# Top-k cross-attention stage of a PixArt block: side work moved between engines and steps, and a reordered opening

**Profiler page.** How to read it: one execution, slowest core, us unless ns; L and a number is a source line. 1 busy time by engine, 2 the same in 40 slices (tenths; PEclk the granted TensorE clock), 3 DMA queues, 4 the chain that set the end, 5 groups by cost and what they waited for, 6 DMA issues and landing times.

```text
span 627.9 us, 15415 instructions
## 1 busy us (share of the span) xinstructions
PE 510.5 (81%) x6557; PEld 375.6 (60%) x6557; DVE 466.8 (74%) x1123; ACT 279.7 (45%) x511; POOL 89.0 (14%) x137
## 2 busy tenths in 40 slices
PE   1767888779788888888977888898989888888886
PEld 1553456456456555655655665576667767776774
DVE  2544999989979999979989999987355456455520
ACT  1263334243335453435335355655366555644542
POOL 7013600110000210000120321301111201000000
PEclk9875879976969988968969888989799999999995
DMA  8000000000000000000000000000000000000000
GB/s 246 10 2 0 2 2 2 1 1 3 1 1 2 2 2 1 3 1 1 3 1 1 1 2 3 1 2 2 1 1 2 7 7 6 2 6 6 6 6 4
DMA packets 5022, 5.51 MB, mean 9 GB/s; under 512 B 502, under 2 KB 4124, under 8 KB 4956
## 3 DMA queue, kind: packets, MB, share of 16 engines
q1 hardware_dynamic: 4392, 3.42, 2.0%
q0 software_dynamic: 240, 0.85, 0.4%
q10 hardware_dynamic: 324, 0.27, 0.2%
HBM read 4.02 MB, written 0.52 MB: 7 GB/s over the span
## 4 chain that ended last, share of the span: by engine, by line
DVE 40%; PE 26%; issue 23%; ACT 8%; POOL 2%; DMA 1%; SPq 0%; POOLq 0%; DVEq 0%; ACTq 0%
DVE s L789 10%; DVE top_c L785 9%; DVE top L792 8%; DVE s L795 8%; PE wide L1043 6%; ACT pT L574 2%; PE wide L1085 2%; PE bank L1133 2%; PE wide L1076 2%; PE bank L1120 1%; PE bank L922 1%; DVE early L745 1%; PE wide L1072 1%; DVE early L743 1%; DMA x<-in_x 1%
## 5 line engine op out<-in xcount | busy, mean ns | idle before, releaser
L574 ACT ACTIVATE pT<-wide 128x1024 f32<-128x1024 f32 x128 | 130.9, 1023 | 128.8 <-PE wide L1085 128.8
L802 DVE TENSOR_REDUCE top_l<-wide 128x1 f32<-128x512 f32 x128 | 82.5, 686 | 73.9 <-PE wide L1043 73.7
L1043 PE MATMUL wide<-kc_m,qc_z 32*128 32x512 f32 x256 | 99.4, 751 | 11.6 <-DVE s L789 9.4
L785 DVE MAX8 top_c<-wide 128x8 f32<-128x512 f32 x128 | 82.4, 686 | 24.2 <-PE wide L1043 24.2
L1043 PE MATMUL wide<-early,qc_z 32*128 32x512 f32 x256 | 77.0, 652 | 19.4 <-ACT pT L574 19.3
L1085 PE MATMUL wide<-q_aug,kc_m 32*128 32x128 f32 x1024 | 86.8, 313 | 0.0
L789 DVE MATCH_REPLACE8 s<-top_c,wide 128x512 f32<-128x512 f32 x128 | 86.2, 681 | 0.0
L795 DVE MATCH_REPLACE8 s<-top,s 128x512 bf16<-128x512 f32 x128 | 85.6, 677 | 0.0
L792 DVE MAX8 top<-s 128x8 f32<-128x512 f32 x128 | 81.7, 681 | 0.0
L1085 PE MATMUL wide<-q_aug,early 32*128 32x128 f32 x1024 | 77.2, 291 | 1.8 <-ACT pT L574 1.8
L1085 PEld LDWEIGHTS wide<-q_aug,kc_m 32*128 32x128 f32 x1024 | 72.5, 210 | 0.0
(11 more groups left out here) (190 smaller groups left out, 746.3 us busy)
## 6 DMA issues: line engine op xcount, KB each, us to landing
w_cond<-in_L_xcond_w_ada POOLq DMA_DIRECT2D x1, 576.0 KB, 5.3
w_m<-in_L_xcond_w_m SPq DMA_DIRECT2D x1, 512.0 KB, 5.1
x<-in_x SPq DMA_DIRECT2D x1, 256.0 KB, 5.4
w_m<-in_L_xcond_w_m SPq DMA_DIRECT2D x1, 256.0 KB, 5.2
out<-x SPq DMA_DIRECT2D x4, 64.0 KB, 2.1
x<-in_x SPq DMA_DIRECT2D x1, 192.0 KB, 6.2
w_qkv<-in_L_xcond_w_qkv ACTq DMA_DIRECT2D x1, 192.0 KB, 6.3
out<-x SPq DMA_DIRECT2D x4, 48.0 KB, 1.5
```

Of the source, the lines that this page charges most:

```text
L574: s_.activation(pT[:, (u // 2) % 2, u % 2, :], wide[1][:], ACT.Exp, scale=SCALE).then_inc(expd, 1)
L785: v.max(top_c[:, jj, rows], bank[j]).then_inc(mx, 1)
L802: v.tensor_reduce(top_l[:, jj, at:at + 1], bank[j], AX_X, ALU.max).then_inc(mx, 1)
L1043: mm(bank[j], q[rows], k[rows], start=True, stop=True).then_inc(sc_mm, 1)
```

**Timings so far.**

| | before |
|---|---|
| time, median of 3 runs (lowest to highest) | 631.97 us (630.77 to 636.60) |
| the profiled execution: its own time, its span | 629.63 us, 627.9 us |
| TensorE, matmuls: busy | 510.5 us (81%) |
| VectorE: busy | 466.8 us (74%) |
| ScalarE: busy | 279.7 us (45%) |
| GpSimd: busy | 89.0 us (14%) |
| from 60 to 340 us (280 us): VectorE, TensorE, ScalarE, GpSimd busy | 261.9, 234.3, 113.1, 32.2 us |
| from 430 to 570 us (140 us): VectorE, TensorE, ScalarE, GpSimd busy | 73.5, 122.0, 75.9, 14.4 us |
| granted TensorE clock, 0 to 60, 60 to 130, 200 to 270, 500 to 570 us | 0.79, 0.84, 0.95, 1.00 |

**Computes.**

```python
x = x + g_msa * self_attn(ln(x) * (1 + sc_msa) + sh_msa)     # 16 heads of 8, windows of 64, rolled by 32
x = x + g_mca * topk_cross(ln(x) * (1 + sc_mca) + sh_mca, ctx)
x = x + g_mlp * (silu(u[..., :512]) * u[..., 512:] @ w_m2 + b_m2)    # u = h @ w_m1 + b_m1
x = x + softmax(q1 @ k1.T / sqrt(8)) @ v1 @ Wp + bp          # q1, k1, v1 from ada_ln(x), ada_ln(ctx)

# topk_cross, for each head and query, over 512 keys:
top_s, top_i = jax.lax.top_k(q @ k.T / sqrt(8), 16)
o = softmax(top_s) @ v[top_i]
```

**Modification.** In the top-k steps, self-attention's scores are copied out by ScalarE; VectorE takes the window maxima from the copy, GpSimd subtracts them. ScalarE also copies out the outputs of self-attention, of its projection, of the cross-attention's projection, the MLP's second half and its result; GpSimd then normalises, multiplies and adds. VectorE's remaining small operations stand between the two halves of a search or at other step numbers, and most side work moves by one to three steps. Self-attention's turned tiles get bank 7 to themselves. In the opening, matmuls on constants run first; the context's first quarter is loaded and turned ahead of the projection; the gate and bias rows come after the self scores; VectorE normalises for the first cross-attention; a first score waits for the query copies that it reads.

```diff
@@ GpSimd
+            def soft_self(b, r):
+                groups = e_self[:, r, :].rearrange("p (g k) -> p g k", k=WIN)
+                pool.wait_ge(S_max, 4 * b + r + 1)
+                g.tensor_tensor(groups, groups, mx_self[:, r, 0:8].unsqueeze(2).broadcast_to([P, 8, WIN]),
+                                ALU.subtract).then_inc(S_sub, 1)
+            def norm_self(b):
+                pool.wait_ge(S_rd, b + 1)
+                g.tensor_tensor(o_self.rearrange("p (g d) -> p g d", d=D), o_acc[:, :, 0:D],
+                                rd_self.unsqueeze(2).broadcast_to([P, 2 * H, D]), ALU.mult).then_inc(S_norm, 1)
+            def added(tau):
+                pool.wait_ge(y_out, tau + 1)
+                pool.wait_ge(xp_set[1], tau // 2 + 1)
+                g.tensor_tensor(x[:, tau, :], y_tile[:, tau % 2, :], xp[:, tau, :], ALU.add).then_inc(x_new, 1)
...
                 g.tensor_tensor(a_mlp[:, kk, :], a_mlp[:, kk, :], e_mlp[:, kk, :], ALU.mult).then_inc(M_g, 1)
+                pool.wait_ge(M_g, i + 1)
+                pool.wait_ge(M_b, i + 1)
+                g.tensor_tensor(h_mlp[:, kk, :], h_mlp[:, kk, :], a_mlp[:, kk, :], ALU.mult).then_inc(M_h, 1)
@@ ScalarE
+            def scores_out(b, r):
+                act.wait_ge(S_mm, 4 * b + r + 1)
+                s_.activation(e_self[:, r, :], s_bank(b, r), ACT.Copy).then_inc(S_out, 1)
...
-            rstd("A", 2)
-            rstd("A", 3)
             rstd("B", 0)
             modulated("B", 0, bank[6][:, 0:L])
             q_cross(0)
             values_out("c", 0)
+            rstd("A", 2)
+            rstd("A", 3)
...
+                s_.activation(h_mlp[:, kk, :], bank[7][:, L:2 * L], ACT.Identity,
+                              bias=col(b1 + 4 + kk)).then_inc(M_b, 1)
@@ VectorE
             stats("B", 0)
+            dve.wait_ge(ln["B"]["rs"], 1)
+            for t in (0, 1):
+                v.tensor_scalar(xn["B"][:, 0, t, :], x[:, t, :], mv["B"][:, t, 0:1], rs["B"][:, t:t + 1],
+                                ALU.subtract, ALU.mult).then_inc(ln["B"]["xn"], 1)
...
                     v.match_replace(s1[:, j, :], top_c[:, jj, rows], bank[j], TAKEN).then_inc(mr, 1)
+                if u // PER_B < B - 1 and 3 <= u % PER_B <= 6:
+                    window_max(u // PER_B + 1, u % PER_B - 3)
+                if u // PER_B < B - 1 and u % PER_B == 9:
+                    inverse_self(u // PER_B + 1)
+                if tail(u, 0) is not None:
+                    o_reciprocal(tail(u, 0))
                 for j in (0, 1):
                     dve.wait_ge(mr, n + j + 1)
                     v.max(top2[:, j, :], s1[:, j, :]).then_inc(mx2, 1)
...
-            def mlp_hidden(b, kk):
-                v.scalar_tensor_tensor(h_mlp[:, kk, :], bank[7][:, L:2 * L], col(b1 + 4 + kk), a_mlp[:, kk, :], ALU.add,
-                                       ALU.mult).then_inc(M_h, 1)
-            def added_mlp(b):
...
@@ TensorE
+            pe.wait_ge(warm_set, 2)
+            for _ in range(14):
+                mm(bank[0], ones_b[:], low_b[:], start=True, stop=True)
             pe.wait_ge(ident_set, 2)
             pe.wait_ge(vec_in, N_VEC)
             t_.transpose(bank[7][:, 0:NVEC], vecs[:], ident[0:NVEC, 0:NVEC]).then_inc(cols_T, 1)
-            turn_tiles("A", 0, bank[4])
+            for _ in range(4):
+                mm(bank[0], ones_b[:], low_b[:], start=True, stop=True)
...
             last.then_inc(mods_mm, 1)
+            turn_tiles("A", 0, bank[4])
...
-                    pe.wait_ge(S_pT, 4 * b + r)
+                    pe.wait_ge(S_out, 4 * (b - 1) + r)
...
-                    last = t_.transpose(s_bank(b, r)[:, i * P:(i + 1) * P], e_self[:, r, i * P:(i + 1) * P], ident[:])
+                    last = t_.transpose(turn_bank(b, r)[:, i * P:(i + 1) * P], e_self[:, r, i * P:(i + 1) * P], ident[:])
...
-            gate_rows(0, bank[6])
-            pe.wait_ge(diag_set, 8)
-            mm(bank[5], ones_f[:], ob_diag.rearrange("p g n -> p (g n)"), start=True, stop=True).then_inc(rows_mm, 1)
+            context_T("c", 0)
             project(0)
             project_v(0)
             for r in range(RG):
                 scores_self(0, r)
+            gate_rows(0, bank[6])
+            mm(bank[5], ones_f[:], ob_diag.rearrange("p g n -> p (g n)"), start=True, stop=True).then_inc(rows_mm, 1)
...
+                if u in (0, 2, 4, 6):
+                    pe.wait_ge(qc_set, u // 2 + 1)
...
+                if b < B - 1 and 3 <= k <= 6:
+                    scores_self(b + 1, k - 3)
                 if u % 2 == 0 and 2 <= u <= 2 * NPAIR:
                     augment(u // 2 - 1)
-                if b < B - 1 and 4 <= k <= 7:
-                    turn_self(b + 1, k - 4)
                 if weighted_quad(u) is not None:
                     weighted(weighted_quad(u))
+                if b < B - 1 and 5 <= k <= 8:
+                    turn_self(b + 1, k - 5)
```

More of the change, by code:

```diff
@@ L137, in pixart_kernel @@
         rd_self = early[:, 6976:7008]
+        o_acc = early[:, 7008:7296].rearrange("p (g e) -> p g e", e=DV)
+        y_self = early[:, 7296:7552].rearrange("p (t n) -> p t n", t=2)
+        oT_self = early[:, 7552:7808]
         kl_m = early[:, 0:8192].rearrange("p (i j n) -> p i j n", i=B, j=JJ)
@@ L226, in tail, with gathered_tile, turn_bank, mlp_up_at @@
         def tail(u, at):
-            tau, k = divmod(u - at - 12, 8)
+            tau, k = divmod(u - (13, 0, 15, 17)[at], 8)
             if k == 0 and 0 <= tau < NT:
                 return tau
-            tau, k = divmod(u - at - 14, 8)
+            tau, k = divmod(u - (14, 0, 16, 17)[at], 8)
             return tau if k == 0 and NT <= tau < 2 * NT else None
+        def gathered_tile(u):
+            tau, k = divmod(u - 11, 8)
+            if k == 0 and 0 <= tau < NT:
+                return tau
+            tau, k = divmod(u - 14, 8)
+            return tau if k == 0 and NT <= tau < 2 * NT else None
+        def turn_bank(b, r):
+            return bank[r] if b == 0 else bank[7]
+        def mlp_up_at(u):
+            b, k = divmod(u - 14 - PER_B, PER_B)
+            return (b, k) if 0 <= b < B and k < 4 else None
+        def mlp_down_at(u):
+            b, k = divmod(u - 19 - PER_B, PER_B)
+            return b if 0 <= b < B and k == 0 else None
         def aug_bank(i):
@@ L248, in vs_bank @@
         def vs_bank(b):
-            return bank[7] if b == 0 else bank[6]
+            return bank[5] if b == 0 else bank[6]
         def kv_bank(s):
@@ L372, in o_normed, with added_self, added_mlp @@
                                 ALU.mult).then_inc(o_norm, 1)
+            def soft_self(b, r):
[7 more added lines that the diff above has]
+                                rd_self.unsqueeze(2).broadcast_to([P, 2 * H, D]), ALU.mult).then_inc(S_norm, 1)
+            def added_self(b):
+                pool.wait_ge(A_yout, b)
+                pool.wait_ge(xp_set[0], b + 1)
+                g.tensor_tensor(x[:, 2 * b:2 * b + 2, :], y_self, xp[:, 2 * b:2 * b + 2, :],
+                                ALU.add).then_inc(A_x, 1)
+            def added(tau):
+                pool.wait_ge(y_out, tau + 1)
+                pool.wait_ge(xp_set[1], tau // 2 + 1)
+                g.tensor_tensor(x[:, tau, :], y_tile[:, tau % 2, :], xp[:, tau, :], ALU.add).then_inc(x_new, 1)
+            def added_mlp(b):
+                pool.wait_ge(M_yout, b + 1)
+                pool.wait_ge(xp_set[2], b + 1)
+                g.tensor_tensor(x[:, 2 * b:2 * b + 2, :], y_mlp[:], xp[:, 2 * b:2 * b + 2, :],
+                                ALU.add).then_inc(C_x, 1)
             g.memset(ones_f[:], 1.0).then_inc(diag_set, 1)
@@ L397, in mlp_gated @@
                 g.tensor_tensor(a_mlp[:, kk, :], a_mlp[:, kk, :], e_mlp[:, kk, :], ALU.mult).then_inc(M_g, 1)
+                pool.wait_ge(M_g, i + 1)
+                pool.wait_ge(M_b, i + 1)
+                g.tensor_tensor(h_mlp[:, kk, :], h_mlp[:, kk, :], a_mlp[:, kk, :], ALU.mult).then_inc(M_h, 1)
             for u in range(STEPS):
                 b, k = divmod(u, PER_B)
+                if b < B - 1 and 3 <= k <= 6:
+                    soft_self(b + 1, k - 3)
                 if tail(u, 0) is not None:
                     o_normed(tail(u, 0))
+                if tail(u, 3) is not None and tail(u, 3) < NT:
+                    added(tail(u, 3))
                 if b == 0:
@@ L405, in _ @@
                         gated(k)
-                    if k == 4:
-                        pool.wait_ge(late_in, 16 * 8)
+                    if k == 8:
+                        pool.wait_ge(late_in, 16 * 7)
                         for i in range(B):
                             gated_weights(i, 1)
-                    if k == 6:
-                        for i in range(B):
-                            gated_weights(i, 2)
+                    if k in (10, 13, 14, 15):
+                        gated_weights(max(0, k - 12), 2)
                 if b < 2 and k == 1:
@@ L415, in _ @@
                 if b < B - 1:
```

(177 more changed lines are left out.)

76 lines of the change are left out of this document (33 added, 43 removed).

**Outcome.** New time over old: 0.928, so faster.

| | before | after |
|---|---|---|
| time, median | 631.37 us (628.62 to 636.60, 4 runs) | 587.85 us (581.96 to 589.24, 4 runs) |
| ratio, 95% interval | | 0.928 (0.920 to 0.937) |
| span of the profiled execution | 627.9 us | 587.4 us |
| opening, up to the first search | 55.7 us | 49.0 us |
| steps 0 to 63, top-k | 374.3 us | 348.9 us |

The kernel is faster by 43.5 us; the two profiled executions differ by 40.5 us, and the table cuts that up by the starts of VectorE's first instruction in steps 0, 64, 80 and 127.

What follows compares the result with a forecast made beforehand. VectorE was taken to set the pace from 55.7 to about 430 us, with the last stage bound elsewhere. From 632 us, 16 us for the top-k stage and 7 us for the opening were subtracted: 609 us, between 597 and 622.

Steps and rivals of the forecast that it cites:

- VectorE's work that leaves the top-k steps: Top-k stage: twelve subtractions (8.3 us), nine MLP products (4.1 us), fourteen additions and normalisations (about 5 us) leave VectorE: 17 us.
- the waits: Top-k stage: 3 us of VectorE's waits for scores come back, 4 us go to new waits.
- VectorE's waits for scores: Top-k stage: 15.2 us before, some from self-attention steps where TensorE waits for that step's exponential; 3 us come back.
- new waits in mid-search: Top-k stage: window maximum and reciprocals now stand in the middle of a search, costing 4 us.
- the turned tiles of self-attention: Self-attention steps: tiles turned a step later, in a bank of their own, to get back 3 us of waits.
- The slower outcome: 28 steps with self-attention or MLP work: relay holds up TensorE 1.3 us each, 36 us against 23, 645 us; slower: 0.05.
- the last stage keeps its time: From 430 us on: the last stage is bound elsewhere, so its time does not change.
- The opening: Before the first search: moved rows, earlier modulation, fewer query-copy waits and normalising on VectorE give 6 to 8, say 7 us.
- the moved rows: Opening: gate and bias rows, between modulation and projection from 20.92 to 24.07 us, move behind the self scores: 3 us.
- the earlier modulation: Opening: modulation, 5.55 us of small matmuls, may start earlier and run sooner: 2 us.

Runs made afterwards that it cites:

- the late copy alone: Changed kernel with the weighed values copied out by ScalarE and turned back by TensorE in one step, self-attention's exponential and turned tiles left as changed: 597.72 us.

**Why the prediction was too careful.**

The change took the kernel from 631.4 to 587.9 us; the prediction was 609 us, with 597 to 622 us as its range. The direction was right, and so was the size of VectorE's work that leaves the top-k steps; two other terms were not: the top-k steps gave 25.5 us where 16 were counted, and what lies behind them 8.3 us where nothing was.

**The main cause: in the top-k steps, which give 25.5 of the 40.5 us, VectorE's arithmetic and the order of the side work share the gain evenly.** With all that arithmetic put back on VectorE, and everything else as changed, the kernel took 603.5 us, 15.6 us more than the changed one. Its top-k steps took 361.6 us, against 374.3 us before and 348.9 us after: 12.7 us come from the arithmetic and 12.7 us from the copies and the order, at a VectorE busy time as before. The prediction counted 17 us of VectorE's work out of the stage, and it was 18.0 us (353.85 to 335.86 us busy). How much of such work reaches the end differed: with the twelve subtractions alone back the kernel took 598.2 us, VectorE's busy time in the stage had risen by 9.0 us and the stage by 9.3 us, but with all of it back by 16.9 and 12.7 us.

**The step that failed first: the waits.** The prediction got 3 us of VectorE's waits for scores back, and took 4 us off for new waits in mid-search: 1 us lost in all. The second half was near: the waits other than for scores rose by 5.4 us (4.6 to 10.0 us). The first was four times too small: the waits for scores fell by 12.2 us (15.2 to 3.0 us). VectorE's idle time in the top-k steps fell by 7.4 us (20.5 to 13.0 us), and by 11.6 us with the arithmetic back on VectorE (to 8.9 us). What was missed is that TensorE, whose program runs in order, had stood for more side results than the turned tiles of self-attention that the prediction named (12.0 us). Its largest such wait, 13.6 us for ScalarE's copy of the weighed values, is gone because the copy is now made two steps ahead of its use. Putting copy and use back into one step brought 14.5 us of that wait back and cost 9.9 us (597.7 us), 5.3 us of it in the top-k steps. The Trainium skill, "TensorE: Matmul & The Clock Gate", section "Part 3: Packing small matmuls — row/col tiling", says that matmuls start and end strictly in program order. The trace of the kernel before agrees: a score whose bank was free at 172.8 us was written only from 180.1 us, behind a matmul that had stood 2.1 us for the copy, and VectorE then stood 2.1 us for the score. The turned tiles' own bank, on which the prediction relied, is worth nothing that shows: 587.3 us with the shared bank. The slower outcome that the prediction priced at 36 us, TensorE held up by the relay between the three other engines, did not come: none of TensorE's waits in the changed top-k steps is for a result of that relay.

**The step that failed second: "the last stage keeps its time".** Behind the top-k steps 8.3 us went. Of the 6.0 us in steps 64 to 79, the first sixteen of the second cross-attention, 1.2 us is the copy made ahead. The rest does not come from the move to GpSimd, since it stays with all arithmetic on VectorE (44.9 us against 45.4 us). TensorE was granted 0.93 of its clock there before, with a stretch at 0.50, and 1.00 in every run with the new order. Whether the order brings that about or only goes with it was not tried. Steps 80 to 126, in which little was changed and the clock was at 1.00 both times, differ by 0.7 us. The last 3.0 us go with the clock and not with the change: it fell to its lower level at 611 us of 628 before, 17 us ahead of the end, and at 579 us of 587 after, 8 us ahead. With the order as changed and all arithmetic back on VectorE this end took 25.3 us at 0.67, as long as before; without the matmuls on constants it took 21.1 us at 0.91.

**The opening** was counted at 7 us and gave 6.7 us (55.7 to 49.0 us). The projection began 5.3 us earlier (18.8 against 24.1 us), where the prediction had counted 5 us for the moved rows and the earlier modulation. That the total fits to 0.3 us is partly luck, as kernels with the same opening started their first search anywhere from 47.3 to 49.8 us. The eighteen matmuls on constants have no part in it that shows: without them the first search starts at 49.4 us.

**The sum.** Between the two profiled executions it is 12.7 us of arithmetic and 12.7 us of order in the top-k steps, 6.7 us in the opening, 6.0 us in steps 64 to 79 and 3.0 us at the end, less 0.7 us in steps 80 to 126: 40.4 of the 40.5 us, each from one profiled execution of a kernel. Of the order's 12.7 us the copy made ahead accounts for 5.3 us; the rest was not taken apart, and the arithmetic was not moved with the old order left in place. Each of the kernels here also has its own stretches of lower clock in the top-k steps (0.86 to 0.91 in the mean), which may shift its time by some microseconds.

**What to carry to other kernels.**

Where one engine is busy for 95 of 100 us, price each of its side operations at its full duration as the most it can give (three quarters of it came through here, and all of it for the twelve subtractions), and move it even to an engine on which it takes half again as long, if that engine has room. The Trainium skill, "Perfetto Trace Analysis", section "Optimizing Scalar/DVE Operations", says that such a move to GpSimd may make sense where VectorE is saturated, and warns that it might not help because the two share a read port. Here it was worth 15.6 us in the kernel and 12.7 us in the top-k steps, and VectorE's first replacement beside it kept its 681 ns. Then list what an in-order engine waits for besides the stage's own product: each result that it uses in the step that makes it is a wait, and the order of such work was worth as much in the top-k steps as the work moved. And an operation that is taken off the pacing engine must not hold the head of a third engine's queue: with the exponential put ahead of the score copy in ScalarE's step, ScalarE stood 22.0 us for GpSimd, and the kernel took 11.3 us more than with the late copy alone.

**What the runs showed of the hardware.**

VectorE's first replacement was not slowed by GpSimd's work beside it: it takes 681 ns with GpSimd busy for 55.8 us of the stage and with 83.0 us. The profile lists a granted clock of 0.50 from 13 to 25 us behind eighteen matmuls of 512 columns (0.50 to 0.72 in the other kernels that have them), and 1.00 in the same stretch without them, but the same two matmuls of the projection took 1.19 us in both: there the listed clock did not tell how fast TensorE ran.
